# A recommendation tower on eight cores: another order of SyncE's queue, and another form of the last layers

## The edit

In each tile's turn SyncE issues the loads of the tile three ahead first, with the set's loads between their halves, and then the writes of later tiles and the stack copy. The sets become one, three and two pairs of tiles instead of three, two and one, at other tiles. Two more tiles' writes move from the prologue into the loop, and the late gathers are spread otherwise. In the last tile TensorE's high products of unit 1 come earlier, and VectorE's last-but-one sum later. In the head, the samples become the partitions of the second layer, biases come in as rows of matmuls, each half of the first layer is one operation on ScalarE or VectorE, and the last weighted sum is one VectorE operation with a sum over its columns, followed by a transpose.

```diff
-SETS = ((2, 3, 4), (5, 6), (7,))
-SET_AT = (2, 8, 12)
+SETS = ((2,), (3, 4, 5), (6, 7))
+SET_AT = (2, 4, 10)
-LATE_GATHERS = (1,) * 11
+LATE_GATHERS = (2, 1, 1, 1, 1, 1, 2, 2)
-WRITES_AT = {8: 0, 9: 1, 10: 2, 11: 3, 12: 4, 13: 7, 14: 9, 15: 11}
-EARLY_WRITES = 8
+WRITES_AT = {6: 0, 7: 0, 8: 1, 9: 1, 10: 2, 11: 2, 12: 4, 13: 6, 14: 7, 15: 8}
+EARLY_WRITES = 6
+    assert S == P and H2 <= N
...
-        hB = sb("hB", [P, M2, S])
-        yrow = sb("yrow", [1, S])
+        b2 = sb("b2", [1, H2])
+        ones = sb("ones", [1, S])
+        w3 = sb("w3", [P, H2])
+        weighed = sb("weighed", [P, H2])
+        ysquare = sb("ysquare", [P, FIELDS])
+        yrows = sb("yrows", [P, FIELDS])
...
-        biasA = cols[:, 2:2 + M1]
-        biasB = cols[:, 2 + M1:2 + M1 + M2]
-        wC = cols[:, 2 + M1 + M2:2 + M1 + 2 * M2]
...
+        TOP_LOADS = 6 * 16
...
                 for copy in range(2):
                     write_x(sp, t, copy)
             for t in range(TILES):
-                for u in range(EARLY_WRITES, TILES):
-                    if WRITES_AT[u] == t:
-                        sp.wait_ge(gathered[u], 16 * GATHERS)
-                        for copy in range(2):
-                            write_x(sp, u, copy)
-                if t + 1 in SET_AT:
-                    k = SET_AT.index(t + 1)
-
-                    for m in SETS[k]:
-                        for u in range(PAIR_TILES * m, PAIR_TILES * (m + 1)):
-                            sp.wait_ge(x_written[u], 32)
-                    if k:
-                        sp.wait_ge(set_made, k)
-                    else:
-                        sp.wait_ge(alone_late_made, 1)
-                    load_set(k)
-                n = t // PAIR_TILES + 1
-                if t % PAIR_TILES == 0 and ALONE <= PAIR_TILES * n < TILES:
-                    stack_pair(n)
-                if t + X_SLOTS < TILES:
-                    u = t + X_SLOTS
+                u = t + X_SLOTS
+                if u < TILES:
                     sp.wait_ge(x_written[u], 32)
                     if u - OTHER_SLOTS < SPREAD:
                         sp.wait_ge(z0_made, 2 * (u - OTHER_SLOTS + 1))
...
                     sp.wait_ge(short_made, t + 1)
                     sp.wait_ge(z_made[1], t + 1)
                     load_x(sp, u, [0])
+                if t + 1 in SET_AT:
+                    k = SET_AT.index(t + 1)
+
+                    for m in SETS[k]:
+                        for v in range(PAIR_TILES * m, PAIR_TILES * (m + 1)):
+                            sp.wait_ge(x_written[v], 32)
+                    if k:
+                        sp.wait_ge(set_made, k)
+                    else:
+                        sp.wait_ge(alone_late_made, 1)
+                    load_set(k)
+                if u < TILES:
                     sp.wait_ge(z_made[0], t + 1)
                     sp.wait_ge(z_made[2], t + 1)
                     load_x(sp, u, [1])
+                for w in range(EARLY_WRITES, TILES):
+                    if WRITES_AT[w] == t:
+                        sp.wait_ge(gathered[w], 16 * GATHERS)
+                        for copy in range(2):
+                            write_x(sp, w, copy)
+                n = t // PAIR_TILES + 1
+                if t % PAIR_TILES == 0 and ALONE <= PAIR_TILES * n < TILES:
+                    stack_pair(n)
                 if t == TILES - X_SLOTS:
 
                     for u in range(TILES):
...
                     sp.dma_start(wA[0:LOW, 0, :], W_top1[0:LOW, :]).then_inc(top_in, 16)
                     sp.dma_start(wA[:, 1, :], W_top1[LOW:LOW + OUT, :]).then_inc(top_in, 16)
                     sp.dma_start(wB, W_top2.rearrange("(m p) n -> p m n", p=P)).then_inc(top_in, 16)
+                    sp.dma_start(b2[:], last_rows[0:1, :]).then_inc(top_in, 16)
+                    sp.dma_start(w3[:], bass.AP(last_rows.tensor, last_rows.offset + H2, [[0, P], [1, H2]])).then_inc(top_in, 16)
             sp.wait_ge(y_ready, 1)
-            sp.dma_start(out.rearrange("b a -> a b"), yrow[0:1, :]).then_inc(y_out, 16)
+            sp.dma_start(out.rearrange("(g j) a -> g (j a)", g=GROUPS),
+                         bass.AP(yrows[:].tensor, yrows[:].offset, [[FIELDS * yrows[:].ap[0][0], GROUPS], [1, FIELDS]])).then_inc(y_out, 16)
             sp.wait_ge(y_out, 16)
 
         @block.scalar
...
             keep_rights(1, 1)
             round_weights(slice(PAIR + UNIT, HALVED))
             hidden_out(0, 1)
-            direct_out(0)
             for t in range(TILES):
                 round1(0, t)
                 if SPREAD <= t + 2 < TILES:
...
                 round_short(t)
                 if t == 0:
                     round1(1, t)
+                    direct_out(t)
                 if t + 1 < TILES:
                     hidden_out(t + 1, 0)
                     direct_out(t + 1)
...
                     last_out(t - 1)
             last_out(LAST)
 
-            for m in range(0, M1, 2):
-                act.wait_ge(hA_mm, m + 1)
-                nc.scalar.activation(hA[:, m, :], topA[:, m, 0:S], ACT.Relu,
-                                     bias=biasA[:, m:m + 1]).then_inc(hA_ready[0], 1)
-            for m in range(M2):
-                act.wait_ge(hB_mm, m + 1)
-                nc.scalar.activation(hB[:, m, :], (y0 if m else other)[:, 0:S], ACT.Relu,
-                                     bias=biasB[:, m:m + 1]).then_inc(hB_ready, 1)
-            act.wait_ge(y_mm, 1)
-            nc.scalar.activation(yrow[0:1, :], y1[0:1, 0, 0:S], ACT.Copy).then_inc(y_ready, 1)
+            act.wait_ge(hA_mm, 1)
+            nc.scalar.activation(hA[:, 0:LEFTS, :], topA[:, 0:LEFTS, 0:S], ACT.Relu).then_inc(hA_ready[0], 1)
 
         @block.vector
         def _(dve):
...
+            nc.vector.memset(ones[:], 1.0).then_inc(ones_made, 1)
+            nc.vector.memset(ysquare[:], 0.0)
...
                 products1(2, t)
                 if t == 0:
                     sum_direct(t)
-            sum_last(LAST - 1)
             low1(1, LAST)
             low1(2, LAST)
+            sum_last(LAST - 1)
             sum_last(LAST)
 
-            for m in range(1, M1, 2):
-                dve.wait_ge(hA_mm, m + 1)
-                nc.vector.tensor_scalar(hA[:, m, :], topA[:, m, 0:S], biasA[:, m:m + 1], 0.0, op0=ALU.add,
-                                        op1=ALU.max).then_inc(hA_ready[1], 1)
+            dve.wait_ge(hA_mm, 2)
+            nc.vector.tensor_scalar(hA[:, LEFTS:2 * LEFTS, :], topA[:, LEFTS:2 * LEFTS, 0:S], 0.0, None,
+                                    op0=ALU.max).then_inc(hA_ready[1], 1)
+            dve.wait_ge(top_in, TOP_LOADS)
+            dve.wait_ge(hB_mm, 1)
+            nc.vector.scalar_tensor_tensor(weighed[:], other[:, 0:H2], 0.0, w3[:], op0=ALU.max, op1=ALU.mult,
+                                           accum_out=ysquare[:, 0:1]).then_inc(y_summed, 1)
+            dve.wait_ge(y_summed, 1)
+            nc.vector.transpose(yrows[:], ysquare[:]).then_inc(y_ready, 1)
 
         @block.tensor
         def _(pe):
...
                     pe.wait_ge(w1_low, 1)
                 layer1_high(0, t)
                 layer1_short_high(t)
+                if t == LAST:
+                    layer1_high(1, t)
                 layer1_low(0, t)
                 layer1_short_low(t)
                 if t == 0:
                     pe.wait_ge(w1_low, 2)
-                layer1_high(1, t)
+                if t < LAST:
+                    layer1_high(1, t)
                 layer1_high(2, t)
                 if t == LAST:
 
-                    pe.wait_ge(top_in, 4 * 16)
+                    pe.wait_ge(top_in, TOP_LOADS)
                     pe.wait_ge(direct_summed, TILES)
                     pe.wait_ge(plain_made, TILES)
                     pe.wait_ge(short_low, TILES)
...
                 layer1_low(1, t)
             layer1_low(2, LAST)
 
+            pe.wait_ge(ones_made, 1)
+            pe.wait_ge(z0_made, 2 * TILES)
+            nc.tensor.matmul(other[:, 0:H2], ones[:], b2[:], start=True, stop=False)
             pe.wait_ge(last_summed, TILES)
             for m in range(M1):
-                nc.tensor.matmul(topA[:, m, 0:S], wA[:, 1, m * P:(m + 1) * P], sum_high[:], start=False,
-                                 stop=True).then_inc(hA_mm, 1)
+                mm = nc.tensor.matmul(topA[:, m, 0:S], wA[:, 1, m * P:(m + 1) * P], sum_high[:], start=False, stop=True)
+                if m % LEFTS == LEFTS - 1:
+                    mm.then_inc(hA_mm, 1)
             for a in range(M1):
-                pe.wait_ge(hA_ready[a % 2], a // 2 + 1)
-                for m in range(M2):
-                    mm = nc.tensor.matmul((y0 if m else other)[:, 0:S], wB[:, a, m * P:(m + 1) * P], hA[:, a, :],
-                                          start=(a == 0), stop=(a == M1 - 1))
-                    if a == M1 - 1:
-                        mm.then_inc(hB_mm, 1)
-            for m in range(M2):
-                pe.wait_ge(hB_ready, m + 1)
```

(25 more changed lines are left out.)

## What the kernel has to compute

```python
def _cin(x, weights, biases):                       # x: (B, 32, 64)
    hidden, finals = x, []
    for i, (w, b) in enumerate(zip(weights, biases)):
        z = einsum('bhd,bfd->bhfd', hidden, x).reshape(B, hidden.shape[1] * 32, 64)
        y = relu(einsum('bcd,oc->bod', z, w) + b[None, :, None])     # 128 outputs
        if i == 0:
            hidden, direct = y[:, :64, :], y[:, 64:, :]
        else:
            direct = y
        finals.append(direct)
    return concatenate(finals, axis=1).sum(-1)      # (B, 192)

z = _cin(e, [w0, w1], [b0, b1])
h = concatenate([z, dense_ctx], axis=1)             # (B, 208)
h = maximum(h @ W_top1 + b_top1, 0.0)               # (B, 512)
h = maximum(h @ W_top2 + b_top2, 0.0)               # (B, 256)
y = h @ W_top3                                      # (B, 1)
```

## Where the time went without the edit

| What | Value |
|---|---|
| median of 3 runs | 293.08 us (292.39 to 293.23) |
| profiled execution, its own time | 292.75 us |
| its span on the slowest core (core 4) | 290.9 us |
| spans of all cores | 281.8 to 290.9 us |
| TensorE busy | 261.2 us (90%) |
| GpSimd busy | 251.2 us (86%) |
| VectorE busy | 229.4 us (79%) |
| ScalarE busy | 208.6 us (72%) |
| median from issue to landing of an `xoth` load, of an `x_rows` write | 3.5 us, 7.7 us |

### Profiler output for the unedited kernel

One profiled execution on the slowest core, in us unless ns is written; L12 is line 12 of the kernel. 1 busy time (PEld: TensorE's weight loads), 2 busy tenths in 40 slices (PEclk: granted clock), 3 DMA queues, 4 the chain that ended last, 5 costly groups with the idle time before them and its releaser, 6 DMA issues.

```text
span 290.9 us, 3043 instructions; the slowest of 8 cores (281.8 to 290.9 us)
## 1 busy us (share of the span) xinstructions
PE 261.2 (90%) x932; PEld 173.8 (60%) x932; DVE 229.4 (79%) x159; ACT 208.6 (72%) x229; POOL 251.2 (86%) x91
## 2 busy tenths in 40 slices
PE   0099779988879999999999997999999999999895
PEld 0043356463655858585858584766767676757574
DVE  0266959398399998899897699979797799994761
ACT  3066678294698969597969497888877798878613
POOL 4776859947999999999999999999999999989800
PEclk9999879999999999999999999999999999999999
DMA  5599699893999972899985917999859059500000
GB/s 134 114 183 213 122 223 214 133 213 69 197 223 217 242 163 49 181 232 212 232 175 124 219 34 159 220 250 241 185 115 230 18 128 219 137 0 2 0 0 0
DMA packets 22289, 43.80 MB, mean 151 GB/s; under 512 B 13665, under 2 KB 14322, under 8 KB 18434
## 3 DMA queue, kind: packets, MB, share of 16 engines
q1 hardware_dynamic: 20034, 41.00, 65.3%
q10 hardware_dynamic: 1216, 1.56, 2.5%
q0 software_dynamic: 1024, 1.05, 2.3%
HBM read 40.19 MB, written 2.10 MB: 145 GB/s over the span
## 4 chain that ended last, share of the span: by engine, by line
PE 29%; POOL 29%; issue 21%; DMA 9%; ACT 4%; DVE 4%; SPq 3%; DVEq 0%; POOLq 0%; ACTq 0%
POOL zl L312 24%; PE y L859 9%; PE y L796 7%; DMA x_rows<-rows 6%; PE y L865 6%; PE y L837 3%; POOL rows L303 3%; ACT zh L520 2%; PE y L845 2%; DVE zl L704 2%; DMA rows<-in_table,table_rows 1%; DMA xoth<-x_rows 1%; DVE z L698 1%; POOL zql L340 1%; POOL zq L330 1%
## 5 line engine op out<-in xcount | busy, mean ns | idle before, releaser
L312 POOL TENSOR_TENSOR zl<-z,zh 128x2048 fp32r<-128x2048 f32 x45 | 205.9, 4604 | 9.3 <-ACT zh L520 9.1
L698 DVE TENSOR_TENSOR z<-topA,xrot 128x2048 f32<-128x2048 f32 x48 | 109.3, 2277 | 0.0
L520 ACT ACTIVATE zh<-z 128x2048 fp32r<-128x2048 f32 x48 | 90.2, 1906 | 3.5 <-DVE z L698 3.5
L859 PE MATMUL y<-zh,w1h 128*128 128x512 f32 x192 | 76.6, 399 | 4.7 <-ACT zh L520 4.7
L859 PE MATMUL y<-zh,w1l 128*128 128x512 f32 x192 | 76.0, 396 | 0.0
L503 ACT ACTIVATE topA<-y,cols 32x512 f32<-32x512 f32 (+1 forms) x96 | 62.2, 648 | 15.7 <-PE y L815 13.0
L865 PE MATMUL y<-zl,w1h 128*128 128x512 f32 x192 | 58.8, 428 | 4.3 <-POOL zl L312 3.9
L796 PE MATMUL y<-z,w 128*128 128x512 f32 x128 | 59.6, 608 | 0.2 <-DVE z L642 0.2
L865 PEld LDWEIGHTS y<-zl,w1h 128*128 128x128 f32 x192 | 35.8, 189 | 20.1 <-issue 6.7
L859 PEld LDWEIGHTS y<-zh,w1h 128*128 128x128 f32 x192 | 36.9, 192 | 14.5 <-ACT zh L520 3.4
L859 PEld LDWEIGHTS y<-zh,w1l 128*128 128x128 f32 x192 | 36.9, 192 | 7.8
(11 more groups left out here) (62 smaller groups left out, 168.5 us busy)
## 6 DMA issues: line engine op xcount, KB each, us to landing
xrot<-x_rows SPq DMA_DIRECT2D x120, 256.0 KB, 8.1
xoth<-x_rows SPq DMA_DIRECT2D x56, 64.0 KB, 3.5
x_rows<-rows SPq DMA_DIRECT2D x31, 64.0 KB, 7.7
zps<-zqh SPq DMA_DIRECT2D x12, 64.0 KB, 3.4
z<-in_w ACTq DMA_DIRECT2D x1, 640.0 KB, 5.9
rows<-in_table,table_rows POOLq DMA_INDIRECT x32, 7.0
z<-in_w SPq DMA_DIRECT2D x1, 512.0 KB, 10.5
xlow<-x_rows SPq DMA_DIRECT2D x8, 64.0 KB, 2.7
```

The source lines that it names most:

```text
L312: nc.gpsimd.tensor_tensor(zl[:, i, :, :], z[:, i, :, :], zh[:, i, :, :].bitcast(F32), ALU.subtract).then_inc(z_low[i], 1)
L520: nc.scalar.activation(zh[:, i, :, :], z[:, i, :, :], ACT.Copy).then_inc(z_high[i], 1)
L698: nc.vector.tensor_tensor(z[:, i, :, :], hidden, x, ALU.mult).then_inc(z_made[i], 1)
L859: mm = nc.tensor.matmul(y1[:, t % 2, :], w[:, PAIR + UNIT * i + j, :], zh[:, i, j, :], start=False, stop=False)
```

## Forecast, written ahead of the run

The prediction took early tiles to be bound by stalls behind SyncE's queue, the steady stretch by full TensorE and GpSimd. Terms 4.7 + 1.3 + 0.5 = 6.5 us took 293.1 to 286.6 us, range 284.8 to 290.4.

## Timing with the edit

The kernel now needs 1.3% less time.

| What | Before | After |
|---|---|---|
| median, 10 runs each | 293.11 us (290.96 to 295.0) | 289.75 us (287.0 to 306.55) |
| ratio after/before | | 0.9869, 95% interval 0.9829 to 0.9909 |
| profiled execution, its own time | 292.75 us | 290.84 us |
| its span on the slowest core | 290.9 us (core 4) | 289.0 us (core 3) |
| spans of all cores | 281.8 to 290.9 us | 281.8 to 289.0 us |

The change made the kernel faster by 1.3%: 3.8 us of 293.1, by the interval 2.7 to 5.0 us. (Executions in which cores of a die ran at a mean TensorE clock near 0.90 are left out of the ratio; they were frequent in the later runs, so the experiments are read mainly from the traces of the cores that kept their clock.)

A forecast was written before the change was run, and what follows sets the result against it.

The forecast's parts named there:

- early waits removed: Early tiles: ScalarE's two xoth waits nearly vanish and GpSimd's idle 4.27 us goes; worth 4.7 us.
- the order of the last tile: Last tile: VectorE's sum behind its two subtractions, TensorE's high products drawn forward; last products end about 1.3 us earlier.
- the new head: Second head layer: two ScalarE steps and last small matmuls become two VectorE operations of an estimated 0.8 us; saves 0.5 us.
- ScalarE waits for loads that stand behind ten writes in SyncE's queue: Early tiles: ten writes, 9.13 us of issuing, precede the first xoth load; ScalarE idles 5.57 us, then 6.75 us.
- both waits nearly vanish: Early tiles: four writes, about 3.7 us, precede the first xoth load, starting near 44.4; the next avoids the set loads.
- The waits are worth less than their sum: Early tiles: ScalarE's two waits sum to 12.3 us, but GpSimd then becomes the limit, so less is gained.
- The second gather that moves into tile 0: First tile: it costs GpSimd 1 us there; TensorE, full later on, hands on a little less.
- The way to the other side: Several early tiles: late sets, stack copies and writes stall TensorE and GpSimd 2 to 3 us; about 295 us; slower 0.05.

The follow-up runs named there:

- only the front changed: Kernel before with SyncE's order, sets, gathers, write times and ScalarE's direct outputs of tile 0 changed, end as before; ratio 0.9917, interval 0.9815 to 1.0018.

## Looking back

### Why the prediction was right in its direction and too large in its size

The prediction was 286.6 us, 6.5 us less than before: 4.7 us from early waits removed, 1.3 us from the order of the last tile, 0.5 us from the new head. Measured were 289.75 us and a ratio of 0.9869, which is 3.8 us less (2.7 to 5.0). The time lies in the range given, 284.8 to 290.4 us; the gain is six tenths of what was forecast.

**The main cause of the measured outcome is that GpSimd no longer waits in the first tiles.** GpSimd is the full engine there. Before, it waited 0 to 8.5 us between its first subtraction and tile 3, 4.8 us in the mean over the eight cores: 3.0 us for ScalarE, which itself waited 4.0 us for the loads of `xoth` in tile 1 and 5.9 us in tile 2, and 1.8 us for the loads of the first set of pairs. After the change GpSimd waited 0.5 us in all. One core of the kernel before had none of these GpSimd waits and reached tile 3 in 42.56 us; 42.56 + 4.8 is about the mean of 47.3. After the change it is 43.7 us without a wait and 44.25 in the mean. The 3.05 us gained here are the largest part; 1.6 us came at the end of the program, and 1.6 were given back in between. Changing SyncE's order, the sets, the gathers and the writes alone took 1.7 us off the mean stretch from GpSimd's first subtraction to the end, changing the end alone 1.3 us, both together 3.1 us. Putting four writes back ahead of the first load of the loop cost 2.0 us.

Point by point:

- *ScalarE waits for loads that stand behind ten writes in SyncE's queue.* Right. With eight writes ahead instead of four, the wait in tile 1 rose from 0.9 us in the mean to 3.5 us. The price was misread: ten writes in 9.13 us were taken for 0.91 us each, but one of the ten took 3.60 us and the others 0.4 to 0.9, and after the change the four took 1.98 to 2.41 us on two cores instead of 3.7. The Trainium skill says in DMA: Bandwidth & Descriptors, section Anatomy of one DMA, that "any semaphore wait happens on the issuing sequencer before dispatch"; the trace agrees: before the change the first set's loads waited for a written tile, SyncE issued nothing from 58.3 to 66.6 us, and the load of `xoth` behind them left at 70.9.
- *Four writes instead of ten stand ahead of the first load, and the next load no longer waits behind the set's loads, so both waits nearly vanish.* Right, but the second for another reason than the new order. On core 4 the first load was issued at 42.8 us, where it was 49.95 before and 44.4 was forecast; 3.6 us of that gain is the one long write. The second wait went because the first set has one pair instead of three. With the order inside the loop put back alone, the second wait stayed away, and the stretch to the end was only 0.3 us worse. The order inside the loop, with which the description of the change begins, is its smallest part.
- *The waits are worth less than their sum, since GpSimd becomes the limit.* Right: the two waits made 9.9 us in the mean (4.0 + 5.9), and tile 3 came 3.05 us earlier, on the slowest core of before 4.9 us.
- *The second gather that moves into tile 0 costs GpSimd 1 us, and TensorE, full later on, hands on only a little less than was gained.* **This is the step that failed.** The price in tile 0 was right, 1.1 us. But the prediction counted the gather that moved into tile 0 and not those that moved into tiles 6 and 7. It took TensorE for full there, but GpSimd is just as full (14.83 us of 15), so there is no room for two second gathers in a row. From tile 3 to the last subtraction the changed kernel took 181.4 us against 179.8. With one gather left out of tile 0 and one out of tile 6, this came to 180.2, and the whole stretch from 244.2 to 242.0 us, of which 1.1 is tile 0's. The 0.4 us that is left goes with the set that now falls into tile 4: TensorE's step from tile 4 to 5 took 17.2 us, where the set in tile 8 had made one of 16.9 us among steps of 14.9. So the term of 4.7 us was 1.5 us in the mean of the cores (3.05 - 1.6), and 3.3 us on core 4, from which it had been read (its stretch from the first subtraction to the end fell from 249.3 to 244.85 us, 1.2 of it at the end).
- *One core's waits were taken for all.* The prediction read the slowest core before, whose stretch was 249.3 us where the mean was 248.0. The time is that of the core for which start and stretch together are longest. After the change the stretch is 245 us on all cores, and the slowest core is the one that starts late: core 3, whose first subtraction began at 44.7 us. This evenness fits a time that gained more than 3.1 us: in six executions of the kernel before and eleven of the kernel after, the mean core took 287.5 and 284.4 us, 3.1 less, but the slowest 292.0 and 287.6, 4.4 less.
- *The last tile ends 1.3 us earlier.* Right, a little more: from the last plain products of TensorE to ScalarE's last step it was 15.4 us and is 13.8, 1.6 us less.
- *The new head saves 0.5 us.* Wrong. Its operations saved 0.2 us, and the output then took about 0.55 us longer from its issue to the end (2.0 to 2.1 us over the cores, 1.5 to 1.6 before), so the head lost 0.3 to 0.4 us and the whole end gained 1.2 to 1.3 us instead of 1.8. It leaves from four partitions where it left from one. That this is the reason was not tried alone.
- *The way to the other side, late sets and stack copies.* It did not come true after the change, where GpSimd waited at most 0.9 us for a set's load. It is real all the same: with a write that waited for its gather ahead of a stack copy, TensorE waited 0.5 us for the copy on one core and 0.9 us on another.

### What to carry to other kernels

When a wait is removed, ask which engine is full next, and charge that engine for every instruction that the change moves ahead in time, in every tile in which it stays full, not just where the wait was. An engine at 14.83 us of 15 has next to no room: one second gather fitted in here, and two in a row cost 1.2 us. Before an average is taken for the price of one transfer, look at the single ones: nine of ten writes took 0.4 to 0.9 us, and one took 3.6. Before a term is taken from the slowest core, read it on all cores: here one core already ran without the waits, and its stretch (244.4 us, against 244.9 after) told how little was to be had.

### What the runs showed of the hardware

**One transfer in SyncE's queue takes far longer to issue than its neighbours, and it is the same one on every core.** Here it is on core 4, first before the change, then after it behind the four writes and the first loads:

```profile
45.12 3.60 SPq L282 DMA_DIRECT2D x_rows<-rows  x1
```

```profile
40.29 2.41 SPq L285 DMA_DIRECT2D x_rows<-rows  x4
42.81 2.27 SPq L290 DMA_DIRECT2D xoth<-x_rows  x4
...
51.47 3.65 SPq L290 DMA_DIRECT2D xoth<-x_rows  x1
```

Before, it is SyncE's 44th transfer, the eighth of the ten writes, on all eight cores: 2.3 to 4.0 us, where the other nine took 0.4 to 0.9 us on core 4. After the change it is the 58th on all eight cores, the second load of `xoth` one turn later: 2.6 to 4.9 us. There it stands behind the load that ScalarE needed first, and ScalarE did not wait for it. With eight writes ahead it is the 44th again, 1.9 to 4.2 us. The 44th transfer is SyncE's 15th write of rows; in the other order the 58th comes two transfers behind the 15th write. A busy DMA does not suffice for it: the engines' busy share was 1.01 at 20.6 us before (core 4) and at 42.8 us after (core 3), and four writes took 2.00 and 1.98 us there. Why one transfer takes so long was not found.

**TensorE's clock fell in the old end of the program, on some cores.** Before, the end took 20.4 to 20.6 us on six cores and 22.0 and 22.1 us on two. The windows of core 1, one of the two:

```profile
272.00:279.00 7.00, 5.19 (x27) 3.87 (x27) 4.37 (x3) 0.69 (x2) 0.00 (x0) 0.98 0.00 0
279.00:286.00 7.00, 4.62 (x26) 3.96 (x25) 0.70 (x2) 1.60 (x5) 0.00 (x0) 0.74 0.00 0
```

Its last matmuls of the first head layer, and some of the second, in TensorE's timeline:

```profile
278.41 1.82 PE L925 MATMUL topA<-sum_high,rows 128*128 128x128 f32 x8 [1.48 <-DVE sum_high L715]
...
280.02 0.63 PE L930 MATMUL other<-hA,rows 128*128 128x128 f32 x2
280.44 0.64 PE L930 MATMUL y<-hA,rows 128*128 128x128 f32 x2
...
282.15 0.39 PE L930 MATMUL y<-hA,rows 128*128 128x128 f32 x2
282.38 0.39 PE L930 MATMUL other<-hA,rows 128*128 128x128 f32 x2
```

The granted clock was 0.74 in the last stretch. One matmul of f32 data counts as two instructions in these rows. Neighbouring rows are 0.42 us apart in the first part and 0.23 us in the second, the two levels of 1.2 and 2.4 GHz. Just before, TensorE had been idle for 1.48 us, waiting for the last sum (first row). The Trainium skill has these two levels in TensorE: Matmul & The Clock Gate, Part 1, with 106.7 and 55.6 ns from start to start of a matmul of 128 columns; the trace agrees in the ratio. It happened on 3 of 16 cores with the old end (two before, one with only the front changed), and cost 1.5 to 1.6 us each time. All 16 cores waited the same 1.48 us, so the wait alone does not decide it. Of the 48 cores traced with the new end, eight in each of six kernels, none took more than 19.4 us. In the new end TensorE waits 0.85 us for the last sum instead of 1.48. That the shorter wait keeps the clock up was not tested by itself. With it, the new end is worth 1.6 us in the mean instead of 1.25.
